# A decoder layer on one core: another order of the same work on all engines, and weights centred ahead of x in the setup

**Trace summary.** How to read it: one execution, slowest core, us unless ns; L and a number is a source line. 1 busy time by engine, 2 the same in 40 slices (tenths; PEclk the granted TensorE clock), 3 DMA queues, 4 the chain that set the end, 5 groups by cost and what they waited for, 6 DMA issues and landing times.

```text
span 958.2 us, 44881 instructions
## 1 busy us (share of the span) xinstructions
PE 912.8 (95%) x18386; PEld 812.6 (85%) x18386; DVE 845.3 (88%) x1291; ACT 646.4 (67%) x1350; POOL 808.1 (84%) x1032
## 2 busy tenths in 40 slices
PE   4699999999999999999999999999999999999885
PEld 2588888988998899889889998998899899889763
DVE  2779999999999999999999999999999999999752
ACT  2146776777677677767767776677777767767763
POOL 1567888989988998999898999988999999898845
PEclk9899999999999999999999999999999999999997
DMA  4544444433444433334443333444433344443100
GB/s 127 129 104 107 118 118 97 110 94 88 105 119 116 115 95 93 90 94 120 117 119 96 94 95 88 115 118 118 106 95 95 88 104 120 115 112 96 44 12 15
DMA packets 81810, 95.83 MB, mean 100 GB/s; under 512 B 14560, under 2 KB 64864, under 8 KB 81760
## 3 DMA queue, kind: packets, MB, share of 16 engines
q1 hardware_dynamic: 81760, 95.12, 40.9%
HBM read 15.37 MB, written 4.19 MB: 20 GB/s over the span
## 4 chain that ended last, share of the span: by engine, by line
PE 91%; ACT 2%; DVE 1%; SPq 1%; POOL 1%; DMA 1%; issue 1%; POOLq 0%; DVEq 0%; ACTq 0%
PE bank L450 12%; PE slot L475 11%; PE slot L443 7%; PE slot L458 6%; PE slot L405 6%; PE slot L407 6%; PE slot L406 6%; PE slot L434 6%; PE slot L468 5%; PE slot L413 3%; PE slot L414 3%; PE slot L415 3%; PE slot L422 2%; PE bank L573 1%; PE bank L501 1%; PE bank L608 1%
## 5 line engine op out<-in xcount | busy, mean ns | idle before, releaser
L405 PE MATMUL slot<-xnT_split,w_hi 128*128 128x256 f32 x512 | 156.6, 306 | 9.7 <-POOL xnT_split L1150 4.5
L407 PE MATMUL slot<-xnT_split,w_lo 128*128 128x256 f32 x512 | 145.8, 285 | 0.0
L406 PE MATMUL slot<-xnT_split,w_hi 128*128 128x256 f32 x512 | 145.6, 284 | 0.0
L450 PE MATMUL bank<-wo,oT 128*128 128x128 f32 x1024 | 124.7, 275 | 2.4 <-ACT oT L861 1.6
L450 PEld LDWEIGHTS bank<-wo,oT 128*128 128x128 f32 x1024 | 121.9, 192 | 5.6 <-issue 2.9
L405 PEld LDWEIGHTS slot<-xnT_split,w_hi 128*128 128x128 f32 x512 | 98.4, 192 | 11.5 <-ACT v L798 3.7
L406 PEld LDWEIGHTS slot<-xnT_split,w_hi 128*128 128x128 f32 x512 | 99.1, 193 | 0.1
L407 PEld LDWEIGHTS slot<-xnT_split,w_lo 128*128 128x128 f32 x512 | 97.8, 191 | 0.0
L443 PEld LDWEIGHTS slot<-pT,v 64*64 64x64 f32 x4096 | 66.9, 134 | 26.3 <-issue 26.3
L877 DVE TENSOR_TENSOR q_cos<-slot,rope_c 128x1024 f32<-128x1024 f32 x64 | 77.4, 1210 | 2.1 <-PE slot L407 1.5
L877 DVE TENSOR_TENSOR k_cos<-slot,rope_c 128x1024 f32<-128x1024 f32 x64 | 77.5, 1211 | 1.7 <-issue 1.7
(11 more groups left out here) (168 smaller groups left out, 2857.3 us busy)
## 6 DMA issues: line engine op xcount, KB each, us to landing
q_swap<-q_sin SPq DMA_DIRECT2D x256, 128.0 KB, 2.3
k_swap<-k_sin SPq DMA_DIRECT2D x256, 128.0 KB, 2.3
xv<-xnT_split SPq DMA_DIRECT2D x64, 128.0 KB, 2.3
x_in<-in_x SPq DMA_DIRECT2D x64, 64.0 KB, 1.8
x_res<-in_x SPq DMA_DIRECT2D x64, 64.0 KB, 1.8
ctxT<-in_ctx_t SPq DMA_DIRECT2D x64, 64.0 KB, 1.9
out_y<-y SPq DMA_DIRECT2D x64, 64.0 KB, 1.6
probs<-in_w_q SPq DMA_DIRECT2D x1, 512.0 KB, 3.7
```

What stands on the lines that cost most here:

```text
L405: mm(cols, hi, xnT_hi, start=True, stop=False)
L406: mm(cols, hi, xnT_lo, start=False, stop=False)
L407: last = mm(cols, lo, xnT_hi, start=False, stop=True)
L450: last = mm(psum[:, 0:D], oT[t.par][:, pair, :], wo[:, pair, :], start=pair == 0, stop=pair == PAIRS - 1)
```

**Timings so far.**

- median of 3 runs: 960.38 us (959.58 to 963.26)
- the profiled execution: 960.01 us, span 958.2 us
- TensorE matmul busy: 912.8 us (95%)
- VectorE busy: 845.3 us (88%)
- GpSimd busy: 808.1 us (84%)
- ScalarE busy: 646.4 us (67%)
- chain that ended last: TensorE 91%
- L405 split matmul, first of three: 512 times, mean 306 ns
- L406, L407, second and third: 512 times each, mean 284 and 285 ns
- L450 plain matmul of the out projection: 1024 times, mean 275 ns

**Task.**

```python
x = x + attn(layernorm(x))        # 16 heads of 64, rotary q and k, causal softmax, W_qkv, W_out
x = x + xattn(layernorm(x), ctx)  # 16 heads of 8, keys and values from ctx, biases on q, k, v, out
w = (weights >= 0) * 2.0 - 1.0    # signs only
x = x + clip(einsum('bsi,oi->bso', layernorm(x), w) * scale + bias, -100, 100)
```

**Change tried.** The core of the diff, TensorE's setup and the loads:

```diff
-            sp.dma_start(x_in[0][:], x[0:P, :]).then_inc(x_loaded[0], 16)
             sp.dma_start(ident[:], ident_in).then_inc(ident_loaded, 16)
             sp.dma_start(w_raw[0], w_q).then_inc(w_in[0], 16)
+            for par in range(2):
+                sp.dma_start(x_in[par][:], x[par * P:(par + 1) * P, :]).then_inc(x_loaded[par], 16)
...
+            sp.dma_start(w_raw[1], w_k).then_inc(w_in[1], 16)
             for dst, src in small_loads:
                 sp.dma_start(dst, src).then_inc(small_in, 16)
-            sp.dma_start(w_raw[1], w_k).then_inc(w_in[1], 16)
...
                     projection_t(k0_psum, 1, 0).then_inc(t_k0, 2)
...
+                    if not b1.exists(2):
+                        pe.wait_ge(rope_ready, 1)
+                        centred(2)
+                        pe.wait_ge(fw_ready, 1)
+                        pe.wait_ge(v_split, 1)
+                        mm(REST[:, 0:D], centre[:], cwq_raw[:], start=True, stop=True)
+                        mm(REST[:, D:2 * D], centre[:], fw_raw[:], start=True, stop=True).then_inc(rest_centred, 1)
...
+            def centred(of):
+                pe.wait_ge(w_in[of], 16)
+                for to, cols in zip(halves(SPLIT_SLOT[of]), halves(w_raw[of])):
+                    last = mm(to, centre[:], cols, start=True, stop=True)
+                last.then_inc(w_centred, 1)
...
+            pe.wait_ge(centre_ready, 1)
+            for of in SPLIT_ORDER[0:2]:
+                centred(of)
+            run(pe, step, 5)
```

More of the change, by code:

```diff
@@ L35, in decoder_layer @@
     NT = x.shape[0] // P
-    LAST_STAGE = 6
+    LAST_STAGE = 7
     with ExitStack() as ctx:
@@ L221, in run @@
                 body(Step(2 * s))
[L225 to L236, removed]
-                    (5, 1, a_x2T), (3, 1, a_x1T), (0, 1, a_xT)]
@@ L245, in decoder_layer @@
-        c_scores_psum_b = c_probs_t_psum_a = k0_psum = c_scores_psum_a = c_probs_t_psum_b = slot[2]
-        k1_psum = slot[2]
+        Q0, SCORES_A, Q1, SCORES_B = range(4)
+        in_slot0 = [(1, 1, d_q0), (2, 0, d_sub), (1, 1, d_q1), (2, 1, d_sub)]
+        ATTEND_A, V_A, C_PROBS_T_A, PROBS_T_B, ATTEND_B, V_B, PROBS_T_A = range(7)
+        in_slot1 = [(3, 0, a_oT), (2, 0, a_v), (4, 0, a_cpT), (3, 1, a_pT), (3, 1, a_oT), (2, 1, a_v), (2, 0, a_pT)]
+        C_ATTEND_B, C_SCORES_B, K0, C_ATTEND_A, C_SCORES_A, C_PROBS_T_B, K1 = range(7)
@@ new lines, in decoder_layer @@
+        in_slot2 = [(5, 1, a_coT), (4, 1, d_csub), (1, 1, d_k0), (4, 0, a_coT), (3, 0, d_csub), (4, 1, a_cpT),
+                    (1, 1, d_k1)]
+        C_Q_B, OUT_A, X2_T_A, FFN_A, C_K_B, C_V_A, C_OUT_A, X_T_A, FFN_B = range(9)
+        in_bank0 = [(4, 1, a_cq), (3, 0, d_x1), (5, 0, a_x2T), (5, 0, a_f), (3, 1, a_ck), (3, 0, a_cv),
+                    (4, 0, d_x2), (0, 0, a_xT), (5, 1, a_f)]
+        C_V_B, C_K_A, C_OUT_B, X1_T_A, C_Q_A, OUT_B, X2_T_B, X1_T_B, X_T_B = range(9)
+        in_bank1 = [(4, 1, a_cv), (3, 0, a_ck), (5, 1, d_x2), (3, 0, a_x1T), (3, 0, a_cq), (3, 1, d_x1),
+                    (5, 1, a_x2T), (3, 1, a_x1T), (0, 1, a_xT)]
@@ L322, in step @@
                 a0, b0, a2, b2, a3, b3 = (s.tile(*at) for at in ((0, 0), (0, 1), (2, 0), (2, 1), (3, 0), (3, 1),))
[L323 to L331, removed]
+                b4, a6, b7 = (s.tile(*at) for at in ((4, 1), (6, 0), (7, 1),))
+                if b4.exists():
+                    if b4.exists(2):
+                        sp.wait_ge(t_cv, b4.n - 1)
+                    sp.sem_inc(s_to_ctx)
+                    sp.dma_start(ctxT[b4.par][:], ctx_t[:, bass.ds(b4.n * P, P)]).then_inc(ctx_loaded[b4.par], 16)
                 if a2.exists():
+                    if not a2.looped:
+                        sp.wait_ge(g_xlo, a2.n + 1)
+                    if a2.exists(2):
+                        sp.wait_ge(t_v, a2.n - 1)
                     sp.sem_inc(s_to_xv)
@@ L359, in step @@
                     sp.dma_start(xv[b2.par][:].bitcast(F32), xnT_split[:, :, own(b2)].bitcast(F32)).then_inc(x_moved[b2.par], 16)
+                if a0.exists() and a0.exists(2):
+                    if not a0.looped:
+                        if a0.exists(2):
+                            sp.wait_ge(a_xn[0], a0.n - 1)
+                    sp.sem_inc(s_to_x)
+                    sp.dma_start(x_in[a0.par][:], x[bass.ds(a0.n * P, P), :]).then_inc(x_loaded[a0.par], 16)
+                if b0.exists() and b0.exists(2):
+                    if b0.exists(2):
+                        sp.wait_ge(a_xn[0], b0.n - 1)
+                    sp.sem_inc(s_to_x)
+                    sp.dma_start(x_in[b0.par][:], x[bass.ds(b0.n * P, P), :]).then_inc(x_loaded[b0.par], 16)
                 if b2.exists():
@@ L366, in step @@
                     swap(q_swap[1], q_sin[1], q1_swapped)
[L367 to L371, removed]
+                if b7.exists():
+                    if not b7.looped:
+                        sp.wait_ge(g_y, b7.n + 1)
+                    sp.sem_inc(s_to_y)
+                    sp.dma_start(out[bass.ds(b7.n * P, P), :], y[b7.par][:]).then_inc(y_stored[b7.par], 16)
+                if b3.exists():
+                    if not b3.looped:
+                        if b3.exists(2):
+                            sp.wait_ge(d_x1, b3.n - 1)
+                    sp.sem_inc(s_to_res)
+                    sp.dma_start(x_res[b3.par][:], x[bass.ds(b3.n * P, P), :]).then_inc(res_loaded[b3.par], 16)
+                if a3.exists():
+                    sp.sem_inc(s_to_ctx)
+                    sp.dma_start(ctxT[a3.par][:], ctx_t[:, bass.ds(a3.n * P, P)]).then_inc(ctx_loaded[a3.par], 16)
+                if a6.exists():
+                    sp.wait_ge(g_y, a6.n + 1)
+                    sp.sem_inc(s_to_y)
+                    sp.dma_start(out[bass.ds(a6.n * P, P), :], y[a6.par][:]).then_inc(y_stored[a6.par], 16)
                 if b2.exists():
@@ L375, in step @@
                     swap(k_swap[1], k_sin[1], k1_swapped)
[L376 to L391, removed]
+            run(sp, step, 7)
             for t in (Tile(NT - 2, 0), Tile(NT - 1, 0)):
@@ L479, in step @@
                 a0, b0, b1, a2, b2, a3 = (s.tile(*at) for at in ((0, 0), (0, 1), (1, 1), (2, 0), (2, 1), (3, 0),))
[L480 to L483, removed]
-                        pe.wait_ge(rest_split, 1)
[L485 to L491, removed]
+                b3, a4, b4, a5, b5 = (s.tile(*at) for at in ((3, 1), (4, 0), (4, 1), (5, 0), (5, 1),))
+                if b4.exists():
+                    if not b4.looped:
+                        pe.wait_ge(*read_out(in_bank0, C_Q_B, s))
+                    if not b4.exists(2):
+                        pe.wait_ge(rest_split, 1)
+                    if not b4.looped:
+                        pe.wait_ge(a_x1T, b4.n + 1)
+                    mm(c_q_psum_b[:, 0:P], cwq[:], x1nT[b4.par][:], start=True, stop=True).then_inc(t_cq, 1)
+                if b5.exists():
+                    pe.wait_ge(*read_out(in_slot2, C_ATTEND_B, s))
+                    pe.sem_inc(t_to_co)
+                    cross_attend(c_attend_psum_b, b5).then_inc(t_co, 1)
                 if a3.exists():
@@ L496, in step @@
                     attend(attend_psum_a, a3).then_inc(t_o, 1)
[L497 to L508, removed]
+                if b4.exists():
+                    pe.wait_ge(*read_out(in_slot2, C_SCORES_B, s))
+                    pe.wait_ge(a_cq, b4.n + 1)
+                    cross_scores(c_scores_psum_b, b4).then_inc(t_cs, 1)
+                if b4.exists():
+                    if not b4.looped:
+                        pe.wait_ge(*read_out(in_bank1, C_V_B, s))
+                    if not b4.exists(2):
+                        pe.wait_ge(rest_in, ALL_REST)
+                    mm(c_v_psum_b[:, 0:D], ctxT[b4.par][:], cwv[:].rearrange("p a c -> p (a c)"),
+                       start=True, stop=True).then_inc(t_cv, 1)
                 if a3.exists():
@@ new lines, in step @@
+                if b5.exists():
+                    pe.wait_ge(*read_out(in_bank1, C_OUT_B, s))
+                    if not b5.looped:
+                        pe.wait_ge(a_coT, b5.n + 1)
+                    mm(c_out_psum_b[:, 0:D], coT[b5.par][:], cwo[:], start=True, stop=True).then_inc(t_cout, 1)
+                if a5.exists():
+                    if not a5.looped:
+                        pe.wait_ge(*read_out(in_bank0, X2_T_A, s))
+                    transpose(x2_psum_a[:, 0:P], xn[2][a5.par][:], ident[:]).then_inc(t_x2T, 1)
@@ L624, in step @@
                     transposes(c_probs_t_psum_b, cprobs[b4.par]).then_inc(t_cpT, 1)
+                if a4.exists():
+                    pe.wait_ge(*read_out(in_bank0, C_OUT_A, s))
+                    mm(c_out_psum_a[:, 0:D], coT[a4.par][:], cwo[:], start=True, stop=True).then_inc(t_cout, 1)
                 if b2.exists():
@@ L646, in step @@
                     projection_t(k1_psum, 1, 1).then_inc(t_k1, 2)
+                if b5.exists():
+                    pe.wait_ge(*read_out(in_bank1, X2_T_B, s))
```

(143 more changed lines are left out.)

666 lines of the change are left out of this document (271 added, 395 removed).

**Estimate beforehand.** The prediction took TensorE, busy all 360.00 us of the loop stretch, as the bound. From 960.4 us it took 6 (loop) and 3 (setup) and added 2 (stalls): 953.4, so 953 us, range 944 to 962.

**Outcome.** New time over old: 1.0282, so slower.

The kernel after takes 987.41 us (median of 4 runs, 986.09 to 989.66) against 961.82 us before in the same job: ratio 1.0282, 95% interval 1.0262 to 1.0303. It is 2.8% slower.

What follows compares the result with a forecast made beforehand.

Steps and rivals of the forecast that it cites:

- That only TensorE's own work counts: In the loop, TensorE busy all 360.00 us: only its own lesser work, plus fill and drain losses, can move the end.
- The price of the changes of kind: TensorE's loop: three merged split runs and one small-tile run into Q1 save likely 0.2 us a step, about 6 us.
- The setup: Before the loop: Wv's centring moves behind K0, Q0 starts near 18.5 instead of 22.13 us; net gain about 3 us.
- The stall feared at OUT_A: Between ATTEND_A and OUT_A, 1.3 us instead of 1.7 must fit a 1.01 us ScalarE copy; stalls cost 2 us.
- The way to the other side: In the loop, VectorE and ScalarE fall behind; TensorE waits 0.5 us a step, 16 us, giving 967 us; slower 0.13.

**Why the prediction was wrong.**

**The main cause.** The kernel after is slower because its step of the loop is set by a closed loop through SyncE's in-order DMA queue and GpSimd's list, not by TensorE. The swap of the second half of k is issued 4.5 us after k_sin is written, behind the rest of the q swap, a store, two loads and another store at about 0.6 us an issue, and GpSimd waits 1.88 us a step for it with cprobs standing behind; TensorE loses 1.03 us a step waiting for cprobs and for what comes behind it. A step is 28.66 us instead of 27.72. The number that shows it: with two transfers of the queue issued earlier (the load of ctxT for tile A and that swap), and every computing engine's list left as the change has it, the kernel took 957.17 us instead of 987.41. With the queue left alone and GpSimd's cprobs put ahead of that rotation it took 956.67 us.

**That only TensorE's own work counts.** The prediction took TensorE's full 360 us of 360 as the bound and looked for what it does less; for a later feed it put in 2 us, at one place on TensorE and ScalarE. This held only as long as nothing fed it later. It is the step that failed: the lists of all engines were changed, and the list of SyncE was never priced, although the diff shows that one x load stood between the q1 and the k1 swap before, and two stores, a load of x_res and a load of ctxT after. In its place the late feed cost 0.94 us in each settled step, 25.0 us over 26 steps with the long first one. The prices were in the trace of the kernel before: a swap of four transfers, each issued in 0.5 to 0.6 us, and a landing 2.3 us after an issue starts. The swap was out at 528.56 us and wanted at 535.24; the change spent this slack on both sides, later in the queue and earlier in GpSimd's list.

**The price of the changes of kind.** The prediction gave 0.1 to 0.35 us a step, likely 0.2, for seven changes fewer between plain, split and small-tile matmuls: 0.03 to 0.09 for each of three split runs merged into another, and up to 0.10 for a small-tile run that now goes straight into Q1. Three kernels with the new order have TensorE busy for all of 480 to 840 us (with GpSimd's cprobs put ahead; with ctxT and the k swap issued earlier; with the xv transfer issued behind the x loads and the q swap). Their steps are 27.56 to 27.58 us against 27.72: 0.14 to 0.16 us, in the range.

The terms behind the sum did not come out, so that it fits is in part luck. From start to start, in the traces before and with cprobs ahead, 12 split matmuls take 1.44 us behind other split ones and 1.52 behind plain ones, but the plain group ahead of an entry into split is shorter by the same 0.08: eight transposes of cprobs take 0.79 instead of 0.87, two plain matmuls 0.14 instead of 0.22. A merged run is thus worth about 0.01 us. Nor does the small-tile run that goes straight into Q1 save anything to speak of: before, the two plain matmuls between them and Q1 took 0.25 + 1.52 us, now Q1 and the two plain ones behind it take 1.54 + 0.22. What did get shorter stands at small tiles: the two runs of cross attend take 0.79 + 0.82 instead of 0.79 + 0.90 us, and behind the scores of tile A stands one transpose, 0.05 above its usual 0.11, instead of two matmuls, 0.11 above their usual 0.22. No run isolates these.

Going from plain to small tiles costs the same in both traces: two plain matmuls take 0.32 us from start to start ahead of it and 0.22 elsewhere. The Trainium skill (TensorEngine Tiling (Array Packing), Key Properties) says that a change of tiling mode drains TensorE; these 0.10 us are in line with it. Over 26 steps, with cprobs put ahead, the gain is 2.7 us (720.5 against 723.2), as the first of them is 3.5 us longer (31.60 against 28.14). It is small beside the 25 us lost.

**The setup.** The prediction had the centring start near 8.5 us, Q0 near 18.5 and a gain of about 3 us. The centring started at 6.92 and Q0 at 15.37 instead of 22.13 us, and the first scores came 5.3 us earlier. How much is left at the end can be read only where the loop doesn't wait, as the span less the 26 steps from the sixth to the last run of `rstd_x` on GpSimd. Before, this is 235.0 us (958.2 - 723.2). With GpSimd's cprobs put ahead it is 233.2 (953.7 - 720.5), with ctxT and the k swap issued earlier 235.9, with the xv transfer issued later 235.6. The setup is the same in all three, but not its clock: from 10 to 30 us the mean granted clock is 1.00 in the first and 0.83 in the second. So a gain of 3 us at the end is not shown. Together with the loop, the two best kernels of the new order, 956.67 and 957.17 us, are 4.1 and 3.5 us under the kernel before measured beside each, where the prediction had 9 us ahead of stalls.

**The stall feared at OUT_A.** The prediction gave 2 us of its gain back since only 1.3 us lie now between ATTEND_A and OUT_A. TensorE has no idle time there: C_V_B starts at 509.35 and OUT_A at 509.68 us, 0.33 apart. The stalls are at C_PROBS_T_A and PROBS_T_B, 0.41 and 0.62 us in each step.

**The way to the other side.** The prediction named VectorE and ScalarE as what might no longer keep up, with 0.5 us a step and 967 us. The kind of failure, a starved TensorE, was right, the engine and the size (1.03 us a step, 987 us) were not. VectorE fed TensorE at 343.08 of 360 us busy in the kernel with cprobs ahead. What no row of busy time shows is the in-order queue that issues transfers.

**What to carry to other kernels.**

- When a reordering touches the list of the engine that issues DMAs, count the issues between a tile's writer and its reader on both sides of the change and price them by the issue rows from start to start (here 0.4 to 0.7 us each; one issue less took 0.65 us off a step), as one would price compute. A wait in that list holds everything behind it: here it stood for 9 us of each step for one buffer to come free.
- An engine with slack by busy time may have none in its order. A late input costs what stands behind it in its reader's list; to have the reader do something else first was worth as much here (956.67 us) as to send the transfer earlier (957.17 us).
- To move one transfer forward moves others back. Check the reader of each transfer that is overtaken, or the wait turns up elsewhere: with the k swap issued ahead of four single transfers, GpSimd no longer waited for it, but TensorE waited 0.8 us a step for one of the four, and the kernel took 991.15 us.

**What the runs showed of the hardware that was not expected.**

- The issue of a single SBUF or HBM transfer of 64 KB on SyncE takes 0.33 to 0.40 us and the next one follows 0.4 to 0.7 us after its start; 128 KB in `xv` takes 0.67, and the next follows after 0.92. A swap written as four transfers holds the queue for 2.4 us. The Trainium skill (DMA: Bandwidth & Descriptors, Rules for kernel authors) says that spreading DMAs over several issuing engines only saves sequencer issue time. Here issue time was what set the step, with the DMA engines busy 0.42 of the time; no run here spread them.
- A closed loop over the queue passes a single issue on to every step: 28.66 us with the k swap last, 28.01 with one issue less ahead of it, and 27.58, TensorE's own time, with ctxT and the swap ahead of the two stores and the load of x_res.
- Entering a run of split matmuls from plain ones costs nearly nothing from start to start: the first one is recorded 0.09 us longer than the next (0.37 against 0.28 at 511.61 us) and the next starts 0.20 instead of 0.12 us behind it, but the first itself starts 0.15 us after two plain ones that take 0.22 elsewhere.
